# A fused attention and mixture-of-experts block: GpSimd's wait for a group's routing rows stands behind the tile's products, and VectorE's slot steps stand ahead of the attention weights

## What was changed

On GpSimd, `products` for the tile comes first in the step, and `row_waits` behind it, ahead of the scatters. On VectorE five pieces move forward inside the step: `slot_select` to its head, `slot_over` and `slot_sum` ahead of `attention_added`, `slot_integer`, `expert_count` and `expert_before` ahead of `prob_difference` (which writes `w_att`). No instruction is added, dropped or altered; TensorE's, ScalarE's and SyncE's programs are the same.

```diff
@@ GpSimd, step @@
             def step(i, u, q):
+                if live(i, 0):
+                    products(i, u % 2)
                 g, gb = group_step(i, u, q, SCATTER)
                 if g is not None:
                     row_waits(g)
-                if live(i, 0):
-                    products(i, u % 2)
                 if live(i, SCATTER):
                     scatter((u - SCATTER) % ROWS)
@@ VectorE, step @@
+                if gc is not None:
+                    slot_select(gc, bc)
                 if gh is not None:
                     gate_indices(gh, bh)
                     row_weights(gh, bh)
                     row_tokens(gh, bh)
                     row_experts(gh, bh)
+                if gs is not None:
+                    slot_over(gs, bs)
+                if gc is not None:
+                    slot_sum(gc, bc)
                 if live(i, 7):
                     attention_added(i - 7, (u - 7) % RING)
                 if gh is not None:
                     expert_hot(gh, bh)
                 if gs is not None:
-                    slot_over(gs, bs)
                     slot_pushed(gs, bs)
+                if gc is not None:
+                    slot_integer(gc, bc)
                 if gh is not None:
                     expert_mask(gh, bh)
+                    expert_count(gh, bh)
+                    expert_before(gh, bh)
                 if live(i, 2):
                     prob_difference(i - 2, u % 2)
-                if gh is not None:
-                    expert_count(gh, bh)
-                    expert_before(gh, bh)
...
-                if gc is not None:
-                    slot_select(gc, bc)
...
-                if gc is not None:
-                    slot_sum(gc, bc)
...
-                if gc is not None:
-                    slot_integer(gc, bc)
```

## The program it belongs to

```python
x = L0_attn_x                                     # (2, 4096, 256): 8192 tokens
x = x + attn(layernorm(x))                        # attention over the 8 heads of ONE token
x = x + ffn(layernorm(x))                         # top 2 of 8 experts

def attn(x):                                      # per token: q, k are 8 heads x 2 halves x 16, v is 8 x 32
    attn1 = softmax(q1 . k1 / 2) @ v              # 8 x 8 scores, rotary applied to q and k (by head: cancels)
    attn2 = softmax(q2 . k2 / 2) @ v
    a = attn1 - lam * attn2                       # lam from four small vectors
    a = a * rsqrt(mean(a * a) + eps) * ln_w + ln_b
    return (a * (1 - LAMBDA_INIT)).reshape(b, s, 256) @ Wo

def ffn(x):
    weights, idx = top_k(softmax(x @ w_gate), 2)  # two experts of each token
    oh = one_hot(idx.reshape(-1), 8)
    pos = (cumsum(oh, axis=0) * oh).sum(-1) - 1   # the token's place in its expert's list
    valid = pos < 1024                            # at most 1024 tokens an expert
    exp_x[idx, pos] += x[token] * valid
    a, g = split(einsum('ecd,edf->ecf', exp_x, c_fc), 2)
    out = einsum('ecf,efd->ecd', silu(a) * g, c_proj)
    return (out[idx, pos] * weights * valid).sum over the two experts
```

## Where the time went without the edit

| | us (clock: as a share) |
|---|---|
| median of 3 runs (817.0 to 824.68) | 824.55 |
| the profiled execution | 821.72 |
| its span, first to last instruction | 820.0 |
| VectorE busy | 616.7 (75%) |
| TensorE busy | 697.3 (85%) |
| TensorE's granted clock, mean (1 is 2.4 GHz, 0.5 is 1.2 GHz) | 0.934 |
| GpSimd busy | 516.0 (63%) |
| ScalarE busy | 446.1 (54%) |

### Its profile

The page is one execution under the profiler, slowest core; times in us unless marked ns, Lnnn a source line. Parts: engine busy times, 40 slices in busy tenths (PEclk is TensorE's granted clock), DMA queues, the critical chain, the costliest instruction groups (busy, mean ns, idle before and its releaser), DMA issues.

```text
span 820.0 us, 13237 instructions
## 1 busy us (share of the span) xinstructions
PE 697.3 (85%) x3896; PEld 550.6 (67%) x3896; DVE 616.7 (75%) x1384; ACT 446.1 (54%) x1402; POOL 516.0 (63%) x296
## 2 busy tenths in 40 slices
PE   6989989887898998888989988660399999999992
PEld 3667767665676766666757666550389898988881
DVE  3999999999999999999999999932145455545540
ACT  2557666655665575555655756462155455554541
POOL 3555457747676686576866865865456668656735
PEclk9999999999998999999999999885599999999996
DMA  8940012112121112111110100000234756566524
GB/s 243 340 163 28 26 40 85 60 53 66 52 88 57 54 66 85 59 51 44 52 39 26 28 27 27 2 27 26 80 99 71 152 141 129 98 122 142 71 27 52
DMA packets 57823, 63.48 MB, mean 77 GB/s; under 512 B 7433, under 2 KB 53614, under 8 KB 57760
## 3 DMA queue, kind: packets, MB, share of 16 engines
q1 hardware_dynamic: 42400, 45.66, 17.4%
q0 software_dynamic: 15360, 17.08, 12.1%
HBM read 27.57 MB, written 43.78 MB: 87 GB/s over the span
## 4 chain that ended last, share of the span: by engine, by line
PE 61%; issue 14%; DVE 12%; POOL 7%; ACT 2%; DMA 1%; another core or an unknown queue 0%; SPq 0%; POOLq 0%; ACTq 0%; DVEq 0%
PE bank_a L734 10%; PE bank_qk L699 9%; PE bank_qk L816 8%; POOL v_prod L385 5%; PE bank_v L707 4%; PE bank_wo L827 4%; PE bank_wo L748 4%; PE bank_v L816 4%; PE bank_a L816 4%; PE bank_a L827 4%; DVE s_part L930 2%; DVE qk_dve L924 2%; PE bank_a L740 2%; PE bank_s L715 2%; POOL slot_table L403 1%
## 5 line engine op out<-in xcount | busy, mean ns | idle before, releaser
L385 POOL TENSOR_TENSOR v_prod<-w_att,v_sb 128x2048 f32<-128x2048 f32 x64 | 240.0, 3749 | 165.9 <-DVE g_slot L1066 80.4
L403 POOL DMA_INDIRECT slot_table<-rows,g_slot x128 | 127.0, 992 | 39.1 <-issue 31.9
L734 PE MATMUL bank_a<-ident,v_prod 128*128 128x128 f32 x1024 | 127.7, 280 | 18.2 <-DVE aT_n L968 18.2
L440 POOL DMA_INDIRECT out_dram<-y_sb,e_tok x64 | 99.6, 1556 | 65.2 <-ACT y_sb L623 50.7
L734 PEld LDWEIGHTS bank_a<-ident,v_prod 128*128 128x128 f32 x1024 | 119.8, 144 | 27.5 <-issue 18.9
L699 PE MATMUL bank_qk<-wqkv,xT 128*128 128x512 f32 x256 | 130.4, 635 | 0.9 <-DVE wqkv L871 0.9
L924 DVE TENSOR_TENSOR qk_dve<-bank_qk,k_sb 128x1536 f32<-128x1536 f32 x64 | 111.8, 1747 | 0.0
L930 DVE TENSOR_REDUCE s_part<-qk_dve 128x128 f32<-128x1536 f32 x64 | 111.8, 1746 | 0.0
L707 PE MATMUL bank_v<-wqkv,xT 128*128 128x265 f32 x256 | 73.9, 414 | 35.4 <-ACT v_sb L509 35.4
L707 PEld LDWEIGHTS bank_v<-wqkv,xT 128*128 128x128 f32 x256 | 46.5, 202 | 43.2 <-issue 38.1
L748 PEld LDWEIGHTS bank_wo<-wo_aug,aT_n 128*128 128x128 f32 x256 | 50.1, 198 | 37.1 <-issue 30.4
(11 more groups left out here) (168 smaller groups left out, 1526.6 us busy)
## 6 DMA issues: line engine op xcount, KB each, us to landing
slot_table<-fill SPq DMA_DIRECT2D x8, 1056.0 KB, 12.7
xe<-slot_table SPq DMA_DIRECT2D x16, 528.0 KB
x_ring<-in_L_attn_x_dram SPq DMA_DIRECT2D x16, 512.0 KB
out_dram<-x_ring SPq DMA_DIRECT2D x16, 512.0 KB
w<-in_L_ffn_c_fc_dram SPq DMA_DIRECT2D x8, 768.0 KB
w<-in_L_ffn_c_proj_dram SPq DMA_DIRECT2D x8, 384.0 KB
slot_table<-rows,g_slot POOLq DMA_INDIRECT x128
out_dram<-fill SPq DMA_DIRECT2D x1, 1024.0 KB, 13.6
```

The costliest lines, as they stand in the source:

```text
L385: pool.tensor_tensor(v_prod[b][:, :, :].rearrange("p m (n e) -> p m n e", n=H), w_att[b][:, :, :].rearrange("p n m -> p m n").unsqueeze(3) ...
L403: pool.indirect_dma_start(out=table, out_offset=bass.IndirectOffsetOnAxis(ap=g_slot[gb][:, j, k:k + 1], axis=0), in_=rows[:, r, :], in_off ...
L440: pool.indirect_dma_start(out=out, out_offset=bass.IndirectOffsetOnAxis(ap=e_tok[n % 2][:, k:k + 1], axis=0), in_=y_sb[n % 2][:, k, :], in ...
L734: last = nc.tensor.matmul(bank_a[b][:, k * P:(k + 1) * P], v_prod[b][:, m, k * P:(k + 1) * P], ident[:, :], is_transpose=True, start=(m == ...
```

## Timing with the edit

The kernel now needs 10.6% less time.

The changed kernel takes 735.2 us in the median of 4 runs (734.43 to 737.69), the kernel before 824.03 us (817.0 to 824.68); the ratio is 0.8945 with a 95% interval of 0.8891 to 0.8998. Forecast were 743 us, with 730 to 770 us as the range. The profiled execution took 735.42 us, of which 733.6 are its span.

A forecast was written before the change was run, and what follows sets the result against it. VectorE was taken to be held while GpSimd's products run, in `w_att` and `g_before`. 821.72 less 76.0 us (period 33.1 to 27.6 us a group) less 2.8 us at phase one's end gave 742.9, forecast 743 us, range 730 to 770 us.

The forecast's parts named there:

- What bounds the kernel: Phase one: VectorE instructions with two SBUF inputs stall while GpSimd's products run; `w_att` loses 43.8 us, `g_before` 23.4 us.
- The wait itself: GpSimd's wait for `g_slot`, 80.4 us in 13 pieces, moved behind the products, should end at once.
- `g_before`: the rival: Running count on VectorE: its hold is something else, so moving it keeps the 23.4 us, 766 us; chance 0.08.
- the 23.4 us of before: Running count `g_before` on VectorE: time held beyond its free 0.17 us in the kernel before.
- The spare time ahead of `p_norm`: Between the products' end and VectorE's next two-SBUF-input instruction, `p_norm`: 0.81 us to spare, no hold expected.
- my list of such operations: VectorE between `w_att` and `p_norm`: everything there was said to read a bank or one tensor.
- The period: the term that was mis-sized: Tiles 8 to 63: a group of four tiles falls from 33.1 to 27.6 us, gaining 76.0 us.
- the sum of 742.9: Whole kernel: profiled 821.72 us less 76.0 us for the period and 2.8 us at phase one's end.
- two engines of the same speed that feed each other wait now and then: TensorE and VectorE, both some 27 us a group: occasional waits put the period between 27.04 and 28.0 us.
- my bound of 27.3 us for VectorE: VectorE's need per group: 26.6 us plus up to 0.66 us for the slot selection's three instructions.
- TensorE's own term: TensorE per group of four tiles: 4 x 6.68 us plus 0.32 us for positions, 27.04 us.
- The end of phase one: GpSimd's stop before the last 16 scatters: slot conversion follows `x_ring` directly, 2.8 us earlier, ends 0 and 5 us.

The follow-up runs named there:

- The running count alone: The kernel before with only `expert_count` and `expert_before` moved ahead of `w_att`: 789.3 us, ratio 0.9614.
- the slot steps and the wait alone: The changed kernel with `expert_count` and `expert_before` put back behind `w_att`: 781.8 us, ratio 0.9539.
- the run with 13 terms: The changed kernel with 13 instead of 12 of a head's 16 terms of each score summed on VectorE, 3 instead of 4 on TensorE: 738.7 us, ratio 0.8988.

## Afterwards

### Why the prediction was right, and where it was off

*What bounds the kernel.* Right, and shown: VectorE was "busy" being held. The running count alone, and the slot steps and the wait alone, each give back their own hold. In phase one of all 13 traces, every instruction of two SBUF inputs that starts while products run is held, but for three `p_norm` within the products' last 0.15 us, and none is as long where no products are.

*The wait itself.* I priced the two engines' parts together. The run with GpSimd's old order shows that its part is worth nothing beside VectorE's, which carries the whole gain alone; the run with GpSimd's part alone shows that it is worth 17 us without.

*`g_before`: the rival.* I gave 0.08 to a hold of another origin, since it started ahead of the products. It fell: straight behind a scatter products can keep VectorE out before their recorded start. My reason for the forecast, that the six ends agree with the products' ends, was the better one, and the order of the starts was no evidence against it, because the recorded start seems not to be the moment that counts. What I did not see is that at its old place the count would have been held in every group once the products were on time, 47 us; I priced its move at the 23.4 us of before.

*The spare time ahead of `p_norm`.* I worked out 0.81 us from one tile. In the run without the slot steps' move GpSimd's wait uses it up in one tile of four; that run lost 9 us. In the changed kernel `p_norm` is held once, at the end of phase one, and so is the moved `g_sel` (3.15 us at 455.13). It reads two SBUF tensors too, as `g_hot`, `g_mask`, `g_log` and `g_sub` do, which my list of such operations left out.

*The period: the term that was mis-sized.* I took 27.6 us a group, between TensorE's 27.04 and 28.0; it is 27.1 (372.4 us for 13.75 groups). That is 7.1 of the 7.5 us by which the profiled execution beats the sum of 742.9. The step that failed is "two engines of the same speed that feed each other wait now and then". They are not quite of the same speed: my bound of 27.3 us for VectorE counted the slot selection as if each of its instructions stood alone; by the run with 13 terms its need is near 26.8 us, within my 26.6 to 27.3. And 0.3 us a group is enough that TensorE hardly waits (2.2 us of 372.4); that VectorE's long step with the gate is made up in the three others is my explanation, and not shown by a run. TensorE's own term was some 0.06 us short: positions add 0.42 us to a step, not 0.32.

*The end of phase one.* 6.3 us for 2.8. About half of this is luck. In the profiled execution of before, the last `x_ring` came behind a wait of 3.91 us; in the other 12 traces that wait is 0.8 to 2.2 us. From tile 63 to phase two the four runs with the slot steps at their old place take 42.1 to 43.8 us, and the eight with them moved, the changed kernel's among them, 39.7 to 41.6. So the change is worth 2 to 3 us there, near my 2.8, and the rest is that one wait, whose cause stays open. GpSimd's last stop for `g_slot` is not always gone either: with its old order, the same otherwise, it is 1.08 us. The 2.4 us lost ahead of tile 8, run to run, cancel most of the surplus. So the sum came out 7.5 us high almost wholly by the period.

### What to carry to other kernels

An instruction that grows from 0.28 to 3.65 us without more work is the row to look for: busy time that is a hold. Where the instructions of two engines exclude each other as here, place them as if they were one queue: what must not meet the long one goes ahead of the instruction that releases it, and a wait that releases both at once should be taken apart. Undo one part of such a change as well as doing it alone: the count's move was worth 30 us alone and 47 us as the last piece.

### What the runs showed of the hardware that I had not expected

The hold goes both ways: a VectorE instruction of two SBUF inputs that starts 0.17 us ahead of GpSimd's products goes through at 0.68 us, and the products take 4.12 instead of 3.75 us. And straight behind an indirect DMA's issue on GpSimd the products' hold can begin before their recorded start, once the `w_att` that they wait for has ended: up to 0.49 us before it, at a `g_sel` in the run with GpSimd's old order. The end of the scatter by itself doesn't hold such an instruction: a count at the same place in a scatter with no products straight behind it was free, and so was the `w_att` at 151.40.

It seems to hold something else, which I had passed over. VectorE's copy of the token numbers, one SBUF input, takes 0.16 us in the free case; in 13 of the changed kernel's 16 groups it takes 0.32 to 0.44 us and ends within 0.01 us of the end of a scatter:

```profile
310.53 0.98 POOL L403 DMA_INDIRECT slot_table<-rows,g_slot  x1 [0.30 <-issue]
...
311.07 0.43 DVE L1023 COPY rows<-tok_all 128x4 f32<-128x4 f32 x1
```

That is at most 0.3 us a group here; no run was made for it.
